# Turning the halves of h and x1 with transposing DMAs instead of TensorE

## The chip, the cores and the metric

The kernel runs on one core of one Trainium2 chip. The metric is the device time of one execution in microseconds. The runs shown of the kernel before are three, with a median of 574.37 us (573.91 to 574.47). The profile is of one further execution.

## The reference

One post-norm transformer layer on 2 x 1024 tokens of width 256, in float32 (the feed-forward weights are rounded to three levels per group of 64 first):

```python
x = layernorm(x + attention(x))          # 16 heads of 16, rotary positions, Wq Wk Wv Wo with biases
gate, up = split(x @ ternary(w_gate_up).T)   # 256 -> 2 x 1024
h = silu(gate) * up
hn = h * rsqrt(mean(h * h) + eps)
x = layernorm(x + hn @ ternary(w_proj).T)    # 1024 -> 256
```

The kernel keeps the precision of the feed-forward part by splitting each float32 operand into two float16 halves, a high one (the rounded value) and a low one (the rest), and multiplying both.

## The kernel before, in words

The program is written by hand, engine by engine: each engine has one instruction stream, and semaphores with fixed counts join them. There is no scheduler, so what stands first in a stream is done first. SP issues all DMAs of the kernel, from one stream.

The kernel has two stages. The first, attention with the quantizing of the weights beside it, runs up to about 449 us; the change does not touch it. The second goes over the 16 token tiles of 128 tokens (`tiles`, with the loop body `one(t, ...)` on each engine), three tiles deep: an engine's pass t works on several tiles at once.

What TensorE (PE) does in its pass t, in this order:

- `gate_up(t)`, L581: 16 matmuls of 512 columns. The transposed halves of x1 of tile t (`x1T`) are the stationary operand. The first 8 give the gate, the other 8 the up part, in four PSUM banks (`gu`).
- the transposes of the two halves of h of tile t-2, L598: 2 x 8 transposes of 128 x 128 into PSUM (`hTp`).
- `turn_x1(t+1)`, L562: 4 transposes of the two halves of x1 of tile t+1 into PSUM (`x1Tp`).
- `project_out(t+2)`, L569: the attention output projection of tile t+2, 2 float32 matmuls (the trace counts 4).
- the down projection of tile t-2, L610: 16 matmuls of 256 columns, first with the high half of h transposed (`hT[u][:, 0]`), then with the low one.

What VectorE (DVE) does in its pass t, in this order: z(t-3) = down + x1 (L894); x1(t+1) normalized (L898, waits for a reciprocal root from POOL); statistics of z; the high half of x1(t+1) (L906); the low half (L913); the product hid(t) = silu * up (L920, waits for ScalarE's silu and for `up`); the copy of the transposed x1(t+1) out of PSUM (L884); the low half of h of tile t-1 (L929); the output zo(t-3) (L934); y(t+2) from the output projection (L938), its statistics (L940, L943); and `normalize` of tile t+3 (L878).

ScalarE (ACT) makes silu(t) (L739), the high half of h of tile t-1 (L743), copies both transposed halves of h of tile t-2 out of PSUM (L734, twice), and sums the squares of hid(t) (L751). POOL makes the small reciprocal roots: L1080 for x1, L1086 for h, L1075 for the output. In the last passes DVE takes the copy of the low half (L926).

SP, in this stage, first spreads the last softmax reciprocals (`spread_reciprocals`: L401 a store, a wait for it, L406 a broadcast load of 512 KB), and then stores one output tile a pass (L450). All buffers of the stage come in pairs, taken by the parity of the tile (`u = t % 2`, `nu = 1 - u`).

Of the kernel before, what the change touches and what calls it, by code (L numbers as in the profile page):

```python
# [34 lines left out]
P = 128  # L35
N = B * S
NT = N // P
# [32 lines left out]
HALF = ST // 2  # L70
MROWS = 3
# [4 lines left out]
def layer(nc, x, x_t, w_qk, b_qk, w_v, b_v, w_o, b_o, w_gu, w_p, tables, eye, scratch, rden_scratch, out):  # L76
    with ExitStack() as ctx:
# [157 lines left out]
        hT_sb = [sem("hT_high_sb"), sem("hT_low_sb")]  # L235
        down, z_done, stats2 = sem("down"), sem("z_done"), sem("stats2")
# [93 lines left out]
        def _(sp):  # L330
# [117 lines left out]
            for t in range(NT):  # L448
                sp.wait_ge(zo_done, t + 1)
                sp.dma_start(out[t * P:(t + 1) * P, :], zo[t % 2]).then_inc(out_stored[t % 2], 16)  # L450
# [5 lines left out]
        def _(pe):  # L456
# [115 lines left out]
            def gate_up(t, u, c):  # L572

                if c == 0:
                    pe.wait_ge(x1T_sb, t + 1)
                    ge(pe, silu_done, t)
                if c == F // CH:
                    ge(pe, hid_done, t)
                for a in range(2):
                    for kt in range(KT):  # L580
                        mm = pe.matmul(gu[:, c * CH:(c + 1) * CH], x1T[u][:, a, kt, :], wguT[:, kt, c * CH:(c + 1) * CH],  # L581
                                       start=(a == 0 and kt == 0), stop=(a == 1 and kt == KT - 1))
                if c == F // CH - 1:
                    mm.then_inc(gate, 1)
                if c == 2 * F // CH - 1:
                    mm.then_inc(up, 1)

            def one(t, u, r):
# [4 lines left out]
                if exists(t - 2, NT):  # L593
                    for a in range(2):
                        ge(pe, hT_sb[a], t - 2)
                        pe.wait_ge((hh_done, hl_done)[a], t - 1)
                        for f in range(FT):
                            tr = pe.transpose(hTp[a][:, f * P:(f + 1) * P], hhl[u][:, a, f * P:(f + 1) * P], eyeh[:])  # L598
                        tr.then_inc(hT_ready, 1)
                if exists(t + 1, NT) and not begun:  # L600
                    turn_x1(t + 1, 1 - u)
                if exists(t + 2, NT) and not begun:
                    project_out(t + 2, u)
                if exists(t - 2, NT):
                    pe.wait_ge(x1T_sb, t + 2 if exists(t + 1, NT) else NT)
                    ge(pe, z_done, t - 2)
                    for a in range(2):
                        pe.wait_ge(hT_sb[a], t - 1)
                        for f in range(FT):
                            mm = pe.matmul(dp, hT[u][:, a, f, :], wpT[:, f, :],  # L610
                                           start=(a == 0 and f == 0), stop=(a == 1 and f == FT - 1))
                    mm.then_inc(down, 1)
# [56 lines left out]
        def _(act):  # L669
# [57 lines left out]
            def one(t, u, r):  # L727
                nu = 1 - u

                def copy_hT(a):  # L730
                    if exists(t - 2, NT):
                        act.wait_ge(hT_ready, 2 * (t - 2) + (a + 1))
                        ge(act, down, t - 3)
                        act.activation(hT[u][:, a].rearrange("p f t -> p (f t)"), hTp[a], ACT.Copy).then_inc(hT_sb[a], 1)  # L734
# [5 lines left out]
                if exists(t - 1, NT):  # L740
                    act.wait_ge(inv_done, t)
                    ge(act, hT_ready, 2 * (t - 2))
# [35 lines left out]
        def _(dve):  # L778
# [107 lines left out]
            def one(t, u, r):  # L886
# [16 lines left out]
                if exists(t + 1, NT):  # L903
                    dve.wait_ge(x1_done, t + 2)
                    ge(dve, x1T_ready, t)
# [15 lines left out]
                if exists(t + 1, NT) and not begun:  # L921
                    copy_x1T(t + 1, nu)
                if late(t) and exists(t - 2, NT):
                    dve.wait_ge(hT_ready, 2 * (t - 2) + 2)
                    dve.wait_ge(down, t - 3)
                    dve.tensor_copy(hT[u][:, 1].rearrange("p f t -> p (f t)"), hTp[1]).then_inc(hT_sb[1], 1)  # L926
                if exists(t - 1, NT):
                    dve.wait_ge(hh_done, t)
                    dve.scalar_tensor_tensor(out=hhl[nu][:, 1], in0=hid[nu], scalar=inv[:, nu:nu + 1], in1=hhl[nu][:, 0],  # L929
# [229 lines left out]
```

## Time and profile before

| | us |
|---|---|
| median of the runs | 574.37 |
| the profiled execution's own time | 573.86 |
| its span | 572.1 |
| PE busy | 544.4 (95%) |
| DVE busy | 478.0 (84%) |
| ACT busy | 416.2 (73%) |
| POOL busy | 210.6 (37%) |

The span is what lies between the first and last recorded instruction; the time of the execution is 1.76 us longer. The busy shares are over both stages. The chain of waits, followed back from the end, lies to 84% on PE. The change touches only the second stage, so what bounds that stage is read from its own stretch, about 449 us to the end.

### The profile page before, as it was taken

The page shows a single profiled execution, that of the slowest core. Times are in us where ns is not written, and L with a number is a line of the kernel's source. Part 1 is how long each engine was busy: PE and PEld are TensorE (multiplying, and loading weights), DVE is VectorE, ACT ScalarE, POOL GpSimd, SP SyncE. Part 2 cuts the span into 40 slices and gives each one's busy share as a digit, 9 for nine tenths or more (in the row PEclk, how much of TensorE's full clock was granted, in tenths as well). Part 3 has the DMA queues.
Part 4 walks back from the last instruction along what each step waited for, and adds up shares of the span by engine and source line. Part 5 has one row for each costly group of instructions (what it writes and reads, how often), then busy time and mean ns, then how long its engine had stood idle before and what let it go on. Part 6 is the DMA issues. An engine that isn't in the chain of part 4 may idle for free.

```text
span 572.1 us, 9445 instructions
## 1 busy us (share of the span) xinstructions
PE 544.4 (95%) x3156; PEld 219.8 (38%) x3156; DVE 478.0 (84%) x873; ACT 416.2 (73%) x726; POOL 210.6 (37%) x406
## 2 busy tenths in 40 slices
PE   8975999999999999999999999999999899999994
PEld 3343522333323333333333333333233366666654
DVE  3997999898998988989989889898834488888865
ACT  6444646878878788788787887887787666666672
POOL 0666601254343432533334425310621133333322
PEclk9997999999999999999999999999999999999999
DMA  8969604202302212023021130304100010000001
GB/s 279 354 156 239 158 16 152 63 7 61 66 6 61 44 28 62 7 61 65 9 60 40 31 63 6 62 8 99 33 7 11 13 32 21 19 20 20 20 18 38
DMA packets 25648, 36.00 MB, mean 63 GB/s; under 512 B 5504, under 2 KB 19200, under 8 KB 25600
## 3 DMA queue, kind: packets, MB, share of 16 engines
q1 hardware_dynamic: 25600, 35.41, 24.3%
q8 instruction: 25, 0.41, 0.3%
q14 instruction: 23, 0.19, 0.1%
HBM read 24.45 MB, written 8.52 MB: 58 GB/s over the span
## 4 chain that ended last, share of the span: by engine, by line
PE 84%; DVE 9%; issue 3%; ACT 2%; DMA 1%; POOL 1%; POOLq 0%; DVEq 0%; ACTq 0%; SPq 0%
PE psum L522 22%; PE psum L508 21%; PE psum L493 19%; PE psum L581 8%; PE psum L610 5%; PE psum L569 2%; PE psum L479 2%; PE psum L598 2%; DVE mx L825 2%; DVE resid L805 2%; DVE probs L805 1%; DMA stage<-nmT 1%; PE psum L469 1%; PE psum L460 1%; ACT probs L734 1%
## 5 line engine op out<-in xcount | busy, mean ns | idle before, releaser
L825 DVE TENSOR_REDUCE mx<-psum 128x1 f32<-128x512 f32 x512 | 320.3, 683 | 36.3 <-PE psum L493 34.4
L758 ACT ACTIVATE probs<-psum 128x512 f32<-128x512 f32 x512 | 273.8, 596 | 74.9 <-PE psum L508 73.5
L493 PE MATMUL psum<-stage 96*128 96x512 bf16 x512 | 192.1, 382 | 7.3 <-DVE mx L825 3.6
L508 PE MATMUL psum<-stage 99*128 99x512 bf16 x512 | 192.4, 382 | 1.8 <-ACT probs L758 1.6
L522 PE MATMUL psum<-probs,vst 128*32 128x512 f32 x1024 | 140.5, 605 | 0.0
L508 PEld LDWEIGHTS psum<-stage 99*128 99x128 bf16 x512 | 49.4, 97 | 149.8 <-ACT probs L758 94.3
L493 PEld LDWEIGHTS psum<-stage 96*128 96x128 bf16 x512 | 49.6, 98 | 70.8 <-DVE mx L825 38.8
L581 PE MATMUL psum<-wT,stage 128*128 128x512 bf16 x256 | 58.2, 379 | 1.4 <-ACT osb L718 0.8
L1046 POOL TENSOR_TENSOR tq<-tsign 128x512 bf16<-128x512 bf16 x12 | 13.9, 1156 | 73.3 <-ACT tsign L768 73.3
L522 PEld LDWEIGHTS psum<-probs,vst 128*32 128x32 f32 x1024 | 20.7, 108 | 45.4 <-ACT probs L758 33.8
L1078 POOL TENSOR_SCALAR ve<-mv 128x1 f32<-128x1 f32 x16 | 6.4, 401 | 85.1 <-DVE mv L943 85.1
L1009 POOL CAST negm<-nm 128x8 bf16<-128x8 f32 x32 | 6.1, 191 | 83.7 <-DVE nm L841 83.7
L739 ACT ACTIVATE stage<-psum 128x1024 f32<-128x1024 f32 x16 | 16.4, 1024 | 27.9 <-PE psum L581 27.9
L581 PEld LDWEIGHTS psum<-wT,stage 128*128 128x128 f16 x256 | 24.6, 98 | 31.1 <-issue 4.3
L610 PE MATMUL psum<-wT,probs 128*128 128x256 bf16 x256 | 30.6, 273 | 4.3 <-ACT probs L734 3.7
L920 DVE TENSOR_TENSOR stage<-stage,psum 128x1024 f32<-128x1024 f32 x16 | 19.5, 1221 | 16.3 <-PE psum L581 8.8
L469 PE MATMUL psum<-early,wqk 128*128 128x512 f32 x64 | 29.1, 609 | 3.3 <-DVE probs L805 2.6
L734 ACT ACTIVATE probs<-psum 128x1024 f16<-128x1024 f16 x29 | 28.2, 1020 | 3.8 <-PE psum L598 2.5
L610 PEld LDWEIGHTS psum<-wT,probs 128*128 128x128 f16 x256 | 24.6, 98 | 9.5 <-issue 3.6
L1027 POOL TENSOR_SCALAR gscale<-gsum 128x8 bf16<-128x8 f32 x12 | 2.8, 236 | 51.7 <-DVE gsum L834 51.7
L743 ACT ACTIVATE probs<-stage,inv 128x1024 f16<-128x1024 f32 x16 | 18.3, 1147 | 3.8 <-POOL inv L1086 3.8
L929 DVE SCALAR_TENSOR_TENSOR probs<-stage,inv,probs 128x1024 f16<-128x1024 f32 x16 | 20.4, 1276 | 0.0
(88 smaller groups left out, 561.3 us busy)
## 6 DMA issues: line engine op xcount, KB each, us to landing
stage<-qk_parts SPq DMA_DIRECT2D x32, 192.0 KB, 3.6
stage<-qk_parts SPq DMA_DIRECT2D x32, 128.0 KB, 4.0
qk_parts<-part SPq DMA_DIRECT2D x8, 384.0 KB, 5.0
qk_parts<-wT SPq DMA_DIRECT2D x8, 384.0 KB, 4.7
early<-x_t SPq DMA_DIRECT2D x4, 512.0 KB, 8.2
attn<-w_gu SPq DMA_DIRECT2D x1, 2048.0 KB, 14.1
stage<-qk_parts SPq DMA_DIRECT2D x32, 64.0 KB, 4.0
resid<-x SPq DMA_DIRECT2D x2, 1024.0 KB, 7.0
```

The lines of the kernel that those rows point to most:

```text
L469: mm = pe.matmul(projected[2 * a + e], wqk[:, a, kt, e * P:(e + 1) * P], xT[:, c, kt, :], start=(kt == 0), stop=(kt == KT - 1))
L493: pe.matmul(scores[turn_of(m)], qst[0:KROWS, kk, h, t * P:(t + 1) * P], kst[0:KROWS, kk, h, half * CH:(half + 1) * CH], start=True, stop=T ...
L508: pe.matmul(scoresT[bank_of(i, m)], kst[0:KROWS + MROWS, kk, h, key * P:(key + 1) * P], qst[0:KROWS + MROWS, kk, h, c * CH:(c + 1) * CH], ...
L522: mm = pe.matmul(pv[32 * g:32 * g + 32, :], vst[:, (k + d) % 2, key, h, :], probs[:, (4 * s + g) % 8, :], start=(key == 0), stop=(key == S ...
L581: mm = pe.matmul(gu[:, c * CH:(c + 1) * CH], x1T[u][:, a, kt, :], wguT[:, kt, c * CH:(c + 1) * CH], start=(a == 0 and kt == 0), stop=(a == ...
L610: mm = pe.matmul(dp, hT[u][:, a, f, :], wpT[:, f, :], start=(a == 0 and f == 0), stop=(a == 1 and f == FT - 1))
L734: act.activation(hT[u][:, a].rearrange("p f t -> p (f t)"), hTp[a], ACT.Copy).then_inc(hT_sb[a], 1)
L743: act.activation(hhl[nu][:, 0], hid[nu], ACT.Copy, scale=inv[:, nu:nu + 1]).then_inc(hh_done, 1)
L758: act.activation(probs[:, m % 8, :], scoresT[bank_of(i, m)], ACT.Exp, scale=SCALE).then_inc(exp_done, 1)
L825: dve.tensor_reduce(mx[:, h, c // 2, c % 2:c % 2 + 1], scores[turn_of(m)], AX_X, ALU.max).then_inc(sc_used, 1)
L920: dve.tensor_tensor(hid[u], silu, gu[:, F:2 * F], ALU.mult).then_inc(hid_done, 1)
L929: dve.scalar_tensor_tensor(out=hhl[nu][:, 1], in0=hid[nu], scalar=inv[:, nu:nu + 1], in1=hhl[nu][:, 0], op0=ALU.mult, op1=ALU.subtract).th ...
```

## The change

The transposes of both halves of h for tiles 0 to 13 (`BY_DMA` = 14), and of both halves of x1 for tiles 2 to 15, are taken from PE and issued as transposing DMAs from SP, from SBUF to SBUF. The copies out of PSUM that belonged to them, on ACT and DVE, go with them. A DMA for x1 carries both halves, 128 x 512 in float16 (128 KB). The halves of h have a DMA each, 128 x 1024 in float16 (256 KB). Tiles 14 and 15 of h, and tiles 0 and 1 of x1, stay with PE. The waits on the old copies become waits on the landing of the DMAs. The rest of each stream stays in its order. The diff, cut to its core:

```diff
@@ -68,6 +68,7 @@
...
 HALF = ST // 2
+BY_DMA = NT - 2
 MROWS = 3
...
@@ -233,6 +234,8 @@
...
         hT_sb = [sem("hT_high_sb"), sem("hT_low_sb")]
+        x1T_landed = [sem(f"x1T_landed{u}") for u in range(2)]
+        hT_landed = [[sem(f"hT_{name}_landed{u}") for u in range(2)] for name in ("high", "low")]
         down, z_done, stats2 = sem("down"), sem("z_done"), sem("stats2")
...
@@ -445,9 +448,28 @@
...
 
-            for t in range(NT):
-                sp.wait_ge(zo_done, t + 1)
-                sp.dma_start(out[t * P:(t + 1) * P, :], zo[t % 2]).then_inc(out_stored[t % 2], 16)
+            def turn_h(t, a):
+
+                sp.wait_ge((hh_done, hl_done)[a], t + 1)
+                ge(sp, down, t - 1)
+                sp.dma_start_transpose(hT[t % 2][:, a], hhl[t % 2][:, a]).then_inc(hT_landed[a][t % 2], 16)
+
+            def turn_x1(t):
+
+                sp.wait_ge(x1l_done, t + 1)
+                sp.wait_ge(up, t - 1)
+                sp.dma_start_transpose(x1T[t % 2].rearrange("p a k t -> p (a k) t"), x1hl[t % 2].rearrange("p a n -> p (a n)")
+                                       ).then_inc(x1T_landed[t % 2], 16)
+
+            for t in range(-2, NT):
+                if t + 4 < NT:
+                    turn_x1(t + 4)
+                if t + 2 < BY_DMA:
+                    for a in range(2):
+                        turn_h(t + 2, a)
+                if t >= 0:
+                    sp.wait_ge(zo_done, t + 1)
+                    sp.dma_start(out[t * P:(t + 1) * P, :], zo[t % 2]).then_inc(out_stored[t % 2], 16)
             for u in range(2):
...
@@ -572,7 +594,10 @@
...
                 if c == 0:
-                    pe.wait_ge(x1T_sb, t + 1)
+                    if t < 2:
+                        pe.wait_ge(x1T_sb, t + 1)
+                    else:
+                        pe.wait_ge(x1T_landed[u], 16 * (t // 2))
                     ge(pe, silu_done, t)
...
@@ -590,22 +615,22 @@
...
                         gate_up(t, u, c)
-                if exists(t - 2, NT):
+                if exists(t - 2, NT) and t - 2 >= BY_DMA:
                     for a in range(2):
-                        ge(pe, hT_sb[a], t - 2)
+                        ge(pe, hT_sb[a], t - 2 - BY_DMA)
                         pe.wait_ge((hh_done, hl_done)[a], t - 1)
...
                         tr.then_inc(hT_ready, 1)
-                if exists(t + 1, NT) and not begun:
-                    turn_x1(t + 1, 1 - u)
                 if exists(t + 2, NT) and not begun:
...
                 if exists(t - 2, NT):
-                    pe.wait_ge(x1T_sb, t + 2 if exists(t + 1, NT) else NT)
                     ge(pe, z_done, t - 2)
                     for a in range(2):
-                        pe.wait_ge(hT_sb[a], t - 1)
+                        if t - 2 < BY_DMA:
+                            pe.wait_ge(hT_landed[a][u], 16 * ((t - 2) // 2 + 1))
+                        else:
+                            pe.wait_ge(hT_sb[a], t - 1 - BY_DMA)
                         for f in range(FT):
...
@@ -728,8 +753,8 @@
...
                 def copy_hT(a):
-                    if exists(t - 2, NT):
-                        act.wait_ge(hT_ready, 2 * (t - 2) + (a + 1))
+                    if exists(t - 2, NT) and t - 2 >= BY_DMA:
+                        act.wait_ge(hT_ready, 2 * (t - 2 - BY_DMA) + (a + 1))
                         ge(act, down, t - 3)
...
@@ -739,7 +764,8 @@
...
                     act.wait_ge(inv_done, t)
-                    ge(act, hT_ready, 2 * (t - 2))
+                    if t - 3 >= 0:
+                        act.wait_ge(hT_landed[0][nu], 16 * ((t - 3) // 2 + 1))
                     act.activation(hhl[nu][:, 0], hid[nu], ACT.Copy, scale=inv[:, nu:nu + 1]).then_inc(hh_done, 1)
...
@@ -902,7 +928,10 @@
...
                     dve.wait_ge(x1_done, t + 2)
-                    ge(dve, x1T_ready, t)
+                    if t < 3:
+                        ge(dve, x1T_ready, t)
+                    else:
+                        dve.wait_ge(x1T_landed[nu], 16 * ((t - 1) // 2))
                     dve.tensor_scalar(x1hl[nu][:, 0], x1, UP, None, ALU.mult).then_inc(x1h_done, 1)
...
@@ -918,14 +947,16 @@
...
                     dve.tensor_tensor(hid[u], silu, gu[:, F:2 * F], ALU.mult).then_inc(hid_done, 1)
-                if exists(t + 1, NT) and not begun:
+                if exists(t + 1, NT) and t < 0:
                     copy_x1T(t + 1, nu)
-                if late(t) and exists(t - 2, NT):
-                    dve.wait_ge(hT_ready, 2 * (t - 2) + 2)
+                if exists(t - 2, NT) and t - 2 >= BY_DMA:
+                    dve.wait_ge(hT_ready, 2 * (t - 2 - BY_DMA) + 2)
                     dve.wait_ge(down, t - 3)
...
                     dve.wait_ge(hh_done, t)
+                    if t - 3 >= 0:
+                        dve.wait_ge(hT_landed[1][nu], 16 * ((t - 3) // 2 + 1))
                     dve.scalar_tensor_tensor(out=hhl[nu][:, 1], in0=hid[nu], scalar=inv[:, nu:nu + 1], in1=hhl[nu][:, 0],
```

On PE, two passes in the middle of the stage (tiles named in the code as t and t+1). L569, L610, L581, L598 and L562 are the output projection, the down projection, the gate and up matmuls, and the transposes of h and of x1. Before:

```order
L569 MATMUL psum<-wo,stage 128x256 x2
L610 MATMUL psum<-wT,probs 128x256 x16
L581 MATMUL psum<-wT,stage 128x512 x16
L598 MATMUL psum<-eyeh,probs 128x128 x16
L562 MATMUL psum<-eyeh,stage 128x128 x4
L569 MATMUL psum<-wo,stage 128x256 x2
L610 MATMUL psum<-wT,probs 128x256 x16
L581 MATMUL psum<-wT,stage 128x512 x16
L598 MATMUL psum<-eyeh,probs 128x128 x16
L562 MATMUL psum<-eyeh,stage 128x128 x4
```

After (the lines have moved: L591 is the output projection, L635 the down projection, L606 the gate and up matmuls):

```order
L591 MATMUL psum<-wo,stage 128x256 x2
L635 MATMUL psum<-wT,probs 128x256 x16
L606 MATMUL psum<-wT,stage 128x512 x16
L591 MATMUL psum<-wo,stage 128x256 x2
L635 MATMUL psum<-wT,probs 128x256 x16
L606 MATMUL psum<-wT,stage 128x512 x16
```

The 16 transposes of h and the 4 of x1 are gone from each pass, and what is left stands in the order it had.

On SP, the end of the stream, from the broadcast of the reciprocals on, with the semaphores that a row waits for. Before:

```order
L394 DMA attn<-osb 16x512 [waits o_ready]
L394 DMA attn<-osb 16x512
L395 DMA rsum<-osb 16x1x64
L401 DMA row_sums<-rinv 128x64 [waits rinv_ready]
L406 DMA early<-row_sums 128x1x1024 [waits rinv_stored]
L450 DMA out<-stage 128x256 [waits zo_done] x16
```

After (L461 is x1, L455 the halves of h, high and then low, L472 the store of an output tile):

```order
L404 DMA row_sums<-rinv 128x64 [waits rinv_ready]
L409 DMA early<-row_sums 128x1x1024 [waits rinv_stored]
L461 DMA_TRANSPOSE stage<-stage 128x4x128 [waits up,x1l_done]
L455 DMA_TRANSPOSE probs<-probs 128x8x128 [waits hh_done]
L455 DMA_TRANSPOSE probs<-probs 128x8x128 [waits hl_done]
L461 DMA_TRANSPOSE stage<-stage 128x4x128 [waits up,x1l_done]
L455 DMA_TRANSPOSE probs<-probs 128x8x128 [waits hh_done]
L455 DMA_TRANSPOSE probs<-probs 128x8x128 [waits hl_done]
L461 DMA_TRANSPOSE stage<-stage 128x4x128 [waits up,x1l_done]
L455 DMA_TRANSPOSE probs<-probs 128x8x128 [waits down,hh_done]
L455 DMA_TRANSPOSE probs<-probs 128x8x128 [waits down,hl_done]
L472 DMA out<-stage 128x256 [waits zo_done]
```

The first transposing DMA, that of x1 of tile 2, stands right behind the broadcast. From then on each token tile has x1 of one tile, the two halves of h of the tile two before it, and the output tile two before that.

## Rows read from the trace of the kernel before

**Rows 1.** Chain of waits, one pass and more of the second stage (start, us, what).

```profile
501.73 3.45 PE psum L581 x16
505.18 0.89 PE psum L598 x16
506.07 0.22 PE psum L562 x4
506.30 0.92 PE psum L569 x4
507.22 1.75 PE psum L610 x16
```

**Rows 2.** Timeline, PE and DVE, one pass (start, us, engine, line, what, count, idle before).

```profile
501.57 3.62 PE L581 MATMUL psum<-wT,stage 128*128 128x512 bf16 x16
...
503.41 0.41 DVE L898 TENSOR_SCALAR resid<-stage,mv,rs 128x256 f32<-128x256 f32 x1 [0.43 <-POOL rs L1080]
...
504.38 0.43 DVE L913 SCALAR_TENSOR_TENSOR stage<-resid,stage 128x256 f16<-128x256 f32 x1
...
505.29 1.22 DVE L920 TENSOR_TENSOR stage<-stage,psum 128x1024 f32<-128x1024 f32 x1 [0.48 <-PE psum L581]
...
506.43 0.42 DVE L884 COPY stage<-psum 128x512 f16<-128x512 f16 x1
506.76 1.27 DVE L929 SCALAR_TENSOR_TENSOR probs<-stage,inv,probs 128x1024 f16<-128x1024 f32 x1
...
509.26 0.18 DVE L943 BATCH_NORM_AGGREGATE mv<-st 128x2 f32<-128x6 f32 x1
...
510.65 0.41 DVE L898 TENSOR_SCALAR resid<-stage,mv,rs 128x256 f32<-128x256 f32 x1 [0.43 <-POOL rs L1080]
```

**Rows 3.** DMA issues of the page (count, KB each, median us from issue to landing).

```profile
attn<-osb SPq DMA_DIRECT2D x64, 32.0 KB, 2.0
...
out<-stage SPq DMA_DIRECT2D x16, 128.0 KB, 1.7
```

**Rows 4.** Timeline of SP, three broadcast loads; landings of L394 issued between 389 and 400.

```profile
389.56 1.90 SPq L406 DMA_DIRECT2D early<-row_sums  x3
...
DMA to landing us min/median/max: 2.9/5.8/8.6
```

**Rows 5.** Timeline, start of the second stage, SP, DVE and PE.

```profile
455.17 0.42 DVE L913 SCALAR_TENSOR_TENSOR stage<-resid,stage 128x256 f16<-128x256 f32 x1
...
455.60 0.67 SPq L406 DMA_DIRECT2D early<-row_sums  x1
...
455.88 1.08 PE L569 MATMUL psum<-wo,stage 128*128 128x256 f32 x4
...
457.12 3.63 PE L581 MATMUL psum<-wT,stage 128*128 128x512 bf16 x16 [0.15 <-DVE stage L884]
```

**Rows 6.** Stretches of it (from:to, length, engines' busy time, clock, DMA share, GB/s).

```profile
458.00:460.00 2.00, 2.00 (x11) 0.94 (x10) 1.62 (x5) 0.94 (x1) 0.49 (x2) 1.00 0.54 139
460.00:462.00 2.00, 1.85 (x24) 1.33 (x23) 1.40 (x4) 0.64 (x2) 1.24 (x3) 1.00 0.21 53
```

**Rows 7.** Stretches in the first stage where the granted clock fell and rose.

```profile
48.00:51.00 3.00, 1.13 (x3) 0.95 (x4) 2.90 (x4) 0.82 (x2) 2.25 (x2) 0.56 1.01 220
...
54.00:57.00 3.00, 3.00 (x12) 2.21 (x11) 2.15 (x4) 1.47 (x2) 3.00 (x3) 0.80 1.00 276
```

**Rows 8.** Timeline of PE ahead of and in those stretches.

```profile
46.18 0.61 PE L493 MATMUL psum<-stage 96*128 96x512 bf16 x2 [2.86 <-DMA stage<-qk_parts]
49.87 0.61 PE L493 MATMUL psum<-stage 96*128 96x512 bf16 x1 [3.09 <-DVE mx L825]
```

**Rows 9.** Timeline, hid of tile 3, then hid of tile 15 and what follows it.

```profile
469.11 1.22 DVE L920 TENSOR_TENSOR stage<-stage,psum 128x1024 f32<-128x1024 f32 x1 [1.03 <-PE psum L581]
...
555.80 1.22 DVE L920 TENSOR_TENSOR stage<-stage,psum 128x1024 f32<-128x1024 f32 x1 [2.35 <-PE psum L581]
...
559.58 1.15 ACT L743 ACTIVATE probs<-stage,inv 128x1024 f16<-128x1024 f32 x1 [1.35 <-POOL inv L1086]
```

## The prediction

> **What bounds the kernel now.** I read the chain of waits first. In the second stage it never leaves PE: gate and up 3.45 us, transposes of h 0.89, of x1 0.22, output projection 0.92, down projection 1.75, and then the next pass [rows 1]. Their sum is 7.23 us, and a pass takes 7.24 (hid of tile 3 starts at 469.11, of tile 15 at 555.80, 12 passes apart [rows 9]). So PE is full and sets the pace there.
>
> The timeline of DVE comes second, because DVE is nearly full too. I follow it from one x1 (L898) to the next, 503.41 to 510.65 [rows 2]: x1 to the end of its low half (L913) 1.40 us; a wait of 0.48 for PE's up part; hid (L920) to the copy of x1T (L884) 1.14; that copy to the low half of h (L929) 0.33; from there to the end of the statistics of y (L943) 2.68; from that to the next x1 1.21, which holds POOL's reciprocal root. The last wait stays whatever PE does. Without the 0.48 and the 0.33, DVE needs 1.40 + 1.14 + 2.68 + 1.21 = 6.43 us a pass.
>
> **What the change takes away.** PE loses 0.89 + 0.22 us a pass and would need 3.45 + 0.92 + 1.75 = 6.12. ACT loses two copies and DVE one. ACT's cost nothing before, as PE hid them, so they bring nothing themselves. DVE's 6.43 is over PE's 6.12: the next bound is DVE, and a pass saves 7.24 - 6.43 = 0.81 us as long as the DMAs keep up.
>
> **What it adds: the wait for x1.** The DMA of x1 can't start before the low half is done, and gate and up of that tile can't start before it has landed. Call the time between L. From the start of gate and up to hid takes 505.29 - 501.57 = 3.72 us [rows 2]. In a pass set by DVE the low half ends just where hid starts, so hid of the next tile but one starts no earlier than 6.43 + L + 3.72 after this one. That is two passes: a pass is at least (10.15 + L) / 2. DVE's 6.43 holds up to L = 2.71; at L = 4.33 a pass is back at 7.24.
>
> No row shows a transposing DMA, so L is bounded by plain ones. From below: the output tile, with the same 128 KB, lands 1.7 us after its issue [rows 3]. Above: 32 KB from SBUF to SBUF take 2.0 us [rows 3]; a block of 128 x 128 in float16 is also 32 KB, and x1 has four. One after another they would take 8.0. I take 2.0 to 2.7, near the 1.7 of the row with the same bytes; within that the value doesn't matter, since DVE covers it.
>
> **The wait for h.** The low half is done 1.14 + 1.27 = 2.41 us after hid starts. The down projection needs it at L + 3.45 + 0.92 + 0.87 after the same point, 7.2 us at L = 2.0. That leaves 4.8 us for 256 KB, and 5 us for the high half, which is wanted 0.87 earlier but is ready before the low one is begun. Both cost nothing. The cover goes if they take over twice what a plain 128 KB takes. SP issues in the order in which the data come (x1, high, low, output), so no wait there holds up something that is ready; behind the wait for the low half stands the output store, which DVE wants back two passes later.
>
> **The start.** Here the change costs. x1 of tile 2 is ready at 455.59, but SP issues the 512 KB of the reciprocals first and is free at 456.27 [rows 5]. These bytes run until 460.8 (139 GB/s, then 53 for 2 us, which is 0.76 us at the former rate [rows 6]). A DMA behind such a load can wait for it: of the two moves of 32 KB issued after three such loads at 389.56, the slower landed in 8.6 us [rows 4], where the median is 2.0 [rows 3]. So x1 of tile 2 lands between 456.27 + 1.7 = 458.0 (not held up) and 460.8 + 1.7 = 462.5. I take 461.8, where before gate and up of tile 2 began at 457.12.
>
> PE then has nothing to do from about 457.0 (the end of L569, which no longer waits for x1) to 461.8. In the first stage PE had two short matmuls between idle stretches of 2.86 and 3.09 us [rows 8], and the granted clock fell to its lower level: 0.56 on average in 48 to 51 us [rows 7]. From 49.87 PE was at work again, and the 0.80 of 54 to 57 put the rise at 55.2. I take the same here: 5.3 us at 1.2 GHz do the work of 2.66, so 2.66 us are lost.
>
> **The sum.** Hid of tile 2 starts at 461.8 + 3.72 + 2.66 = 468.2. Hid of tile 3 comes 6.1 later (a DVE pass without an output, which isn't there yet: 0.33 less), at 474.3, against 469.11: 5.2 us lost. Twelve passes of 6.43 give 551.5 for tile 15, against 555.80: 4.3 us gained. What follows is as before: tiles 14 and 15 stay with PE, and the high half of tile 15 at 559.58 waits for the reciprocal root that follows its hid [rows 9], not for a copy that went. So the profiled execution's 573.86 becomes 569.5. It lies 0.5 under the median of the runs; I predict 570.0.
>
> **Rivals.**
>
> *Slow landing.* If L is longer, passes grow with half of it. The 4.3 us are used up at 6.43 + 4.3 / 12 = 6.79 a pass, so L = 3.43 decides. At L = 4 a pass is 7.08 and the time 570.0 + 12 x 0.65 = 577.8; at 5 it is 583.8. For it: a transposing DMA has more to do than a plain one, and the bound of 8.0 lies far beyond. Against it: 128 KB land in 1.7.
>
> *The DMAs are too slow in sum.* A pass needs 640 KB turned, 20 blocks of 128 x 128. If each took the 2.0 us of the 32 KB row and they followed each other, a pass would be 40 us, and the time about 570 + 12 x 33.6, some 970. Against it: 512 KB ran at 139 GB/s here [rows 6], and at that rate 640 KB take 4.7 us.
> The Trainium skill's page "VectorE: DVE Perf Modes", section "The three transpose paths", gives 1309 ns for a 128 x 128 bf16 block through the DMA crossbar and 390 on TensorE; 20 such in a row would be 26 us a pass, an estimate by that page, and the time some 800. The trace's own number for TensorE, 0.89 us for 16 blocks or 56 ns each [rows 1], is far under the page's, so I read both of the page's figures as one block alone, latency included.
>
> *A free start.* If x1 of tile 2 isn't held up by the load, it lands at 458.0, PE idles 1 us, and hid of tile 3 starts at 468.0 (458.1 + 6.12 + 3.72): 1.1 us earlier than before instead of 5.2 later. The time is 570.0 - 6.3 = 563.7. If it is held up but the clock stays, it is 567.3.
>
> *Middling landing.* L of 2.7 to 3.4: a pass of 6.43 to 6.79, the time 570 to 574.
>
> **How the numbers follow.** The forecast (L under 2.7, start held up, with or without the clock's fall) has 0.46, the free start 0.10, the middling landing 0.12 (half of it within 0.2% of before), slow landing 0.24, too slow in sum 0.08. About 0.2%, or 1.1 us, is what can be told from no change. So faster 0.62, same 0.06, slower 0.32. The range goes from 562, a free start with L small and passes a little under 6.43, to 585, slow landing with L = 5.2; beyond it lie the DMAs too slow in sum, the slowest landings and passes set by PE's 6.12. The likeliest case alone runs from 566 to 571.
>
> **What would show it.** From hid to hid a pass should take 6.43 us, without a wait of DVE for PE there. A transposing DMA of x1 should land under 2.7 us after its issue, those of h under 4.8. At the start, gate and up of tile 2 should begin near 461.8, ended by the DMA, with a granted clock near 0.5 for some 5 us after it. I am wrong if PE waits for x1 in the middle of the stage (then L is over 2.7, and the pass says by how much), if it waits for a half of h ahead of the down projection, or if SP is still busy with one DMA when the data of the next are there.

## The result: 571.8 us, a gain of 0.3% where 0.8% was forecast

The changed kernel takes 571.77 us (median of 20 runs, 568.88 to 574.47), the kernel before 573.86 in 20 runs beside it (572.25 to 574.47). The ratio is 0.9968, with a 95% interval of 0.9954 to 0.9983, so the gain is small but clear of the noise. The forecast was 570.0 us. The profiled execution took 571.04 us, its span is 569.2.

I follow hid (L949 now) through the second stage, as [rows 9] did for before. Every kernel is read the same way. The columns are the median of the runs, and from the timeline of the one profiled run the time from hid of tile 0 to hid of tile 3 ("start") and from there to hid of tile 15 ("12 passes").

| kernel | us | start | 12 passes |
|---|---|---|---|
| before | 573.86 | 18.22 | 86.69 |
| after | 571.77 | 24.39 | 77.78 |
| e1: x1 of tile 2 on PE | 569.26 | 22.65 | 78.72 |
| e2: load behind x1 of tile 2 and h of tile 0 | 569.27 | 22.68 | 78.75 |
| e3: only h by DMA | 574.19 | 18.52 | 85.13 |
| e4: only x1 by DMA | 578.36 | 25.37 | 84.15 |
| e5: 26 spare matmuls in the gap | 574.44 | 24.57 | 78.95 |
| e5b: 8 float32 matmuls in the gap | 569.27 | 21.97 | 79.35 |
| e6: h by DMA, x1 on PE, copied by ACT | 560.81 | 16.59 | 75.56 |
| e7: load behind x1 of tile 3 too | 565.78 | 17.18 | 80.39 |
| e8: a spare DMA ahead of each x1 | 581.71 | 24.42 | 89.89 |
| e9: e6 with the load at its old place | 565.76 | 20.72 | 75.57 |
| e10: e6 with x1 copied by DVE | 565.70 | 17.09 | 78.97 |

So the passes of after gained 8.9 us, and its start gave back 6.2.

The profiled run need not be the median one: that of e1 took 573.16 us, the longest of its ten. Two things outside these columns differ between the profiled runs. Hid of tile 0 starts between 449.27 us (e8) and 451.86 (e1). And from hid of tile 15 to the end of the execution it is 17.7 to 18.1 us in before, after, e2, e4, e5b and e7, but 19.0 to 19.9 in the other seven. In those seven the granted clock fell to 0.5 around PE's wait for ACT's copy of h near the end (the last tiles of h stay with PE and ACT), and what stands behind the wait took longer. In e6, for one:

```profile
547.59 3.06 PE L630 MATMUL psum<-wT,probs 128*128 128x256 bf16 x16 [2.56 <-ACT probs L754]
```

After has the same wait of 2.56 us, up to 558.88; there the clock stayed, and the down projection took 1.91. So a difference of 1 or 2 us between two medians says little by itself, and the text goes by the start and the passes.

**The start.** The timeline of after, with SP's, PE's and DVE's rows that answer to [rows 5] (columns as there):

```profile
455.75 0.67 SPq L409 DMA_DIRECT2D early<-row_sums  x1
456.85 1.33 SPq L461 DMA_TRANSPOSE stage<-stage  x1
...
462.97 6.30 PE L606 MATMUL psum<-wT,stage 128*128 128x512 bf16 x16 [7.34 <-DMA stage<-stage]
...
469.38 1.22 DVE L949 TENSOR_TENSOR stage<-stage,psum 128x1024 f32<-128x1024 f32 x1 [7.82 <-PE psum L606]
...
475.44 1.22 DVE L949 TENSOR_TENSOR stage<-stage,psum 128x1024 f32<-128x1024 f32 x1
```

PE idles 7.34 us until x1 of tile 2 has landed, 6.1 us after its issue; its gate and up then take 6.30 us instead of 3.63. The clock shows why, in stretches of after as in [rows 7] (PEclk is the third number from the end):

```profile
456.00:459.00 3.00, 0.00 (x0) 0.00 (x0) 2.86 (x5) 1.76 (x3) 0.00 (x0) 0.86 1.35 113
459.00:462.00 3.00, 0.00 (x0) 0.00 (x0) 1.72 (x5) 0.00 (x0) 1.72 (x4) 0.50 0.60 108
...
465.00:468.00 3.00, 3.00 (x8) 1.06 (x7) 0.00 (x0) 1.40 (x2) 0.00 (x0) 0.50 0.01 0
468.00:471.00 3.00, 3.00 (x19) 2.13 (x18) 1.62 (x2) 1.03 (x2) 0.00 (x0) 0.93 0.41 77
```

It fell to its lower level, 1.2 GHz, while PE had nothing to do, and was back only in the last stretch, after some 5.4 us of work.

**A clean pass.** The timeline of after, one pass from x1 to x1, which answers to [rows 2]:

```profile
507.11 0.41 DVE L924 TENSOR_SCALAR resid<-stage,mv,rs 128x256 f32<-128x256 f32 x1 [0.42 <-POOL rs L1111]
...
508.09 0.43 DVE L942 SCALAR_TENSOR_TENSOR stage<-resid,stage 128x256 f16<-128x256 f32 x1
...
508.43 1.21 DVE L949 TENSOR_TENSOR stage<-stage,psum 128x1024 f32<-128x1024 f32 x1
508.54 1.20 SPq L461 DMA_TRANSPOSE stage<-stage  x1
...
509.56 1.28 DVE L960 SCALAR_TENSOR_TENSOR probs<-stage,inv,probs 128x1024 f16<-128x1024 f32 x1
...
510.99 3.63 PE L606 MATMUL psum<-wT,stage 128*128 128x512 bf16 x16
...
513.45 0.41 DVE L924 TENSOR_SCALAR resid<-stage,mv,rs 128x256 f32<-128x256 f32 x1 [0.42 <-POOL rs L1111]
```

The pass is 6.34 us, and DVE waits in it for POOL's root alone: no wait for PE ahead of hid, no copy of x1T behind it. Of [rows 1] nothing is left on such a pass; the chain of waits of after goes along DVE and POOL's root there, and only where x1 lands late does it go through the DMA and PE:

```profile
488.23 3.75 DMA stage<-stage
...
492.02 3.64 PE psum L606 x16
...
502.10 0.91 DVE stage L949
...
503.23 1.28 DVE probs L960
```

**Landings.** The page's DMA issues of after, to be read against [rows 3] (count, median us from issue to landing):

```profile
probs<-probs SPq DMA_TRANSPOSE x28, 3.2
...
stage<-stage SPq DMA_TRANSPOSE x14, 2.4
```

The halves of h land in 3.2 us, x1 in 2.4. But three of x1's 14 landings behind the first are late: 4.1 us for tile 3 (issued at 462.7), 3.7 at 488.2, 3.1 at 527.5. Here is the second of these in the timeline of after:

```profile
488.23 1.20 SPq L461 DMA_TRANSPOSE stage<-stage  x1
...
492.02 3.63 PE L606 MATMUL psum<-wT,stage 128*128 128x512 bf16 x16 [1.43 <-DMA stage<-stage]
...
495.75 1.22 DVE L949 TENSOR_TENSOR stage<-stage,psum 128x1024 f32<-128x1024 f32 x1 [0.89 <-PE psum L606]
```

And here is what the DMA engines moved in those 4 us (488 to 492, 40 slices of 0.1 us):

```profile
GB/s 0 0 0 0 0 0 0 0 0 0 0 82 164 0 97 192 200 205 210 182 90 29 8 10 15 8 8 10 10 8 10 21 0 0 33 131 195 207 207 220
...
q8 instruction: 1, 0.02, 1.8%
q14 instruction: 1, 0.01, 0.8%
```

In a clean pass (508 to 512) the same row has a sharp end:

```profile
GB/s 0 0 0 0 0 0 0 0 0 0 0 0 0 0 0 0 0 77 210 215 225 218 205 133 29 0 0 0 0 0 49 202 218 223 207 220 230 195 207 202
```

Two packets of queues that fetch instructions run at 489.1 and 489.2, right ahead of x1's bytes. These then flow as always, 0.7 us at some 200 GB/s, but a rest runs on for 1.1 us at 8 to 29 GB/s, which is about what one of 16 engines has of 200 (12.5). The longer of the two fetches takes 1.8% of 16 engines' 4 us, which is 1.15 us of one engine, about as long as the rest. That the two share an engine is an inference; the rows don't name the engine.

### The profile page after: what moved, and what is told of

Same layout as the page of the kernel before. It is cut to its first block, busy times and chain, and to the rows that moved or that the text cites. A ratio compares the mean times of both kernels' runs of the same rounds, so it can differ in the third digit from the quotient of the medians.

```text
span 569.2 us, 8858 instructions
## 1 busy us (share of the span) xinstructions
PE 532.0 (93%) x2876; PEld 204.7 (36%) x2876; DVE 472.0 (83%) x858; ACT 392.4 (69%) x699; POOL 209.9 (37%) x406
## 4 chain that ended last, share of the span: by engine, by line
PE 72%; DVE 15%; issue 5%; DMA 4%; POOL 2%; ACT 2%; DVEq 0%; SPq 0%; POOLq 0%; ACTq 0%
PE psum L544 22%; PE psum L530 21%; PE psum L515 19%; PE psum L606 3%; DMA stage<-stage 3%; DVE probs L960 2%; PE psum L501 2%; DVE mx L851 2%; DVE resid L831 2%; DVE probs L831 1%; DVE stage L949 1%; DMA stage<-nmT 1%; POOL rs L1111 1%; DVE st L971 1%; DVE st L928 1%
## 5 line engine op out<-in xcount | busy, mean ns | idle before, releaser
L606 PE MATMUL psum<-wT,stage 128*128 128x512 bf16 x256 | 61.0, 392 | 12.7 <-DMA stage<-stage 11.2
L606 PEld LDWEIGHTS psum<-wT,stage 128*128 128x128 f16 x256 | 24.5, 100 | 47.0 <-DMA stage<-stage 14.7
L949 DVE TENSOR_TENSOR stage<-stage,psum 128x1024 f32<-128x1024 f32 x16 | 19.5, 1217 | 19.5 <-PE psum L606 11.6
L635 PE MATMUL psum<-wT,probs 128*128 128x256 bf16 x256 | 30.6, 273 | 3.3 <-ACT probs L759 3.3
L635 PEld LDWEIGHTS psum<-wT,probs 128*128 128x128 f16 x256 | 24.9, 98 | 8.3 <-issue 3.6
L777 ACT ACTIVATE stage<-stage 128x1024 bf16<-128x1024 f32 x16 | 16.9, 1057 | 11.2 <-DVE stage L949 11.2
```

The lines of the kernel that those rows point to most:

```text
L635: mm = pe.matmul(dp, hT[u][:, a, f, :], wpT[:, f, :], start=(a == 0 and f == 0), stop=(a == 1 and f == FT - 1))
L949: dve.tensor_tensor(hid[u], silu, gu[:, F:2 * F], ALU.mult).then_inc(hid_done, 1)
```

## The experiments

What there was to tell apart: is the loss at the start the load ahead of x1, or x1's landing as such, and how much of it is the clock; and in the passes, is it x1's landing that leaves no room, h's DMAs in the same queue, or the copies that went. The ratios are to the kernel before, run beside each of them (medians of 573.19 to 573.60); a time "under after" is against its 571.77.

**e1: x1 of tile 2 stays with PE and DVE's copy, as the tiles 0 and 1.**

```diff
-                if t + 4 < NT:
+                if 3 <= t + 4 < NT:
                     turn_x1(t + 4)
...
+                if t == 1:
+                    turn_x1(t + 1, 1 - u)
```

> x1 of tile 2 goes back to PE and DVE, the other 13 tiles of x1 and all of h stay with the DMAs. Theory A (the gain went at the start: x1 of tile 2 lies behind the 512 KB load, and PE's clock falls in the gap): gate and up of tile 2 begin near 457.1 us instead of 463.0, no fall of the clock, hid of tile 3 near 468 instead of 475.4, the time 7 us under the changed kernel's 571.8, so 564 to 566. Rival B (the gain went into slow landings of x1 in the middle passes): the start gains, but the next x1, that of tile 3, takes the same place behind the load; then at most 1 to 2 us, 570 to 571.

Measured: 569.26 us (565.53 to 573.16), ratio 0.9921 (0.9898 to 0.9945): 2.5 under after, about a third of the 7 that were expected, and 3 over the expected time. The timeline of PE (of the longest of the ten runs) says where much of the rest is:

```profile
465.13 1.47 PE L637 MATMUL psum<-wT,probs 128*128 128x256 bf16 x8 [2.56 <-DMA probs<-probs]
...
467.48 1.89 PE L637 MATMUL psum<-wT,probs 128*128 128x256 bf16 x8 [0.88 <-DMA probs<-probs]
```

With x1 out of the way the next in SP's stream stand behind the load, the halves of h of tile 0: the first down projection waits for each of them. PE idles again, the clock falls, and the gate and up that follow take 4.81 us. The wait had only moved on. (This run's end is one of the seven long ones.)

**e2: the load of 512 KB is issued behind x1 of tile 2 and h of tile 0.**

```diff
+                if last < B * KT:
+                    load_reciprocals(first, last)
...
+                if t == -2:
+                    load_reciprocals(B * KT - 1, B * KT)
```

> The 512 KB broadcast of the reciprocals is issued behind the DMAs of x1 of tile 2 and of h of tile 0 instead of ahead of them; nothing else moves. Theory A (held up by the load): x1 of tile 2 lands 2.4 us after its issue, not 6.1; gate and up of tile 2 begin near 458.3 and hid of tile 3 near 468.5; the time is 564 to 566. Rival C (the first transposing DMA is slow by itself): x1 of tile 2 still lands after 6 us, the time stays within 1 us of 571.8.

Measured: 569.27 us (568.28 to 571.47), ratio 0.9935 (0.9913 to 0.9957), 3 over the expected. The timeline:

```profile
457.48 5.06 PE L613 MATMUL psum<-wT,stage 128*128 128x512 bf16 x16 [2.78 <-DMA stage<-stage]
459.39 0.67 SPq L414 DMA_DIRECT2D early<-row_sums  x1
460.66 1.43 SPq L466 DMA_TRANSPOSE stage<-stage  x1
...
467.95 4.74 PE L613 MATMUL psum<-wT,stage 128*128 128x512 bf16 x15 [2.80 <-DMA stage<-stage]
```

x1 of tile 2 now lands 2.5 us after its issue, so the 6.1 of after was the load. But x1 of tile 3 is issued behind the load here and lands in 6.8; and with a gap of 2.8 us the clock fell here, twice: gate and up take 5.06 and 4.74. The expected time counted one victim of the load, x1 of tile 2; with the load moved on, the DMA next behind it was the victim.

**e7: the load behind x1 of tile 3 as well.** The edit is that of e2 with `t == -1`, ahead of h of tile 1.

> As the run with the load behind x1 of tile 2 and h of tile 0, but the load also stands behind x1 of tile 3. Theory A: x1 of tiles 2 and 3 and h of tile 0 all land in 2.4 to 3.3 us; hid of tile 3 near 468 to 469 (a little more if the clock falls in the gap of some 2.8 us ahead of gate and up of tile 2), so 5 to 7 us under the changed kernel: 565 to 567. Rival (what a DMA waits for is not the load): landings stay at 4 us or more at the start and the time at 569.

Measured: 565.78 us (564.41 to 567.42), ratio 0.9871 (0.9849 to 0.9893), as expected. PE's timeline:

```profile
457.43 3.63 PE L613 MATMUL psum<-wT,stage 128*128 128x512 bf16 x16 [2.80 <-DMA stage<-stage]
...
469.62 1.91 PE L642 MATMUL psum<-wT,probs 128*128 128x256 bf16 x16 [1.64 <-DMA probs<-probs]
```

The start is 17.18 us, 7.2 less than in after and 1.0 less than before. h of tile 1 is now the one behind the load and costs 1.64 in the first of the 12 passes. These are 2.6 us longer than in after, with two late landings of x1 (3.7 and 3.8 us) besides. The same idle 2.8 us as in e2 did not bring the clock down here.

**e5 and e5b: the clock by itself.** PE gets matmuls with no use in its gap, nothing else is moved. e5 has 26 of 512 columns in bfloat16, e5b 8 in float32 (the trace counts 16).

```diff
+                if t == 1:
+                    for _ in range(8):
+                        pe.matmul(bank(4), osb[:, 0:P], osb[:], start=True, stop=True)
```

> 26 matmuls of 512 columns, whose result nobody reads, fill PE's gap ahead of gate and up of tile 2; everything else is the changed kernel. Theory A (of the loss at the start the clock's fall is a part of its own): the granted clock stays at 1.0, gate and up of tile 2 still begin when x1 lands, near 463 us, but take 3.6 us instead of 6.3; hid of tile 3 near 472.8 instead of 475.4; the time 2 to 3 us under the changed kernel's. Rival (the fall costs nothing, since another wait follows): no change within 1 us.

> The changed kernel with 8 float32 matmuls, whose result is not used, put on TensorE into its gap at the start, while it waits for x1 of tile 2. Nothing else is moved. Theory: half of the loss at the start is the clock, which falls in the gap; with TensorE at work there gate and up of tile 2 take 3.6 us instead of 6.3, hid of tile 3 starts 2 to 3 us earlier, and the time is 2 to 3 us under the changed kernel's 571.8, so 569 to 570. Rival: the clock falls all the same or what it costs is hidden behind VectorE, and the time stays within 1 us of 571.8. A late landing of x1 at the start would hide the answer in the time; then the stretch of gate and up alone tells it.

e5 took 574.44 us (572.26 to 577.35), ratio 1.0024 (1.0007 to 1.0041), where 2 to 3 us under after were expected, and it does not answer the question: its filling of 5.8 us was too short. The timeline of e5:

```profile
457.66 0.66 SPq L409 DMA_DIRECT2D early<-row_sums  x1
...
464.80 5.07 PE L606 MATMUL psum<-wT,stage 128*128 128x512 bf16 x16 [3.13 <-DMA stage<-stage]
```

The load itself was issued at 457.66, 1.9 us later than in after, with an instruction fetch at 455 while the store ahead of it was under way; PE was done with its filling 3.13 us too early, and the clock fell all the same. e5b took 569.27 (567.66 to 570.79), ratio 0.9928 (0.9907 to 0.995), 2.5 under after, as expected. Its timeline, and under it its clock:

```profile
454.04 7.03 PE L629 MATMUL psum<-osb 128*128 128x512 f32 x16
...
461.80 3.63 PE L606 MATMUL psum<-wT,stage 128*128 128x512 bf16 x16 [0.72 <-DMA stage<-stage]
```

```profile
459.00:462.00 3.00, 2.27 (x6) 0.68 (x5) 1.06 (x3) 0.00 (x0) 0.72 (x2) 1.00 0.86 131
```

x1 lands as late as in after (6.3 us), but gate and up take 3.63 instead of 6.30. So of the 6.2 us that after's start gives back, 2.7 are the clock; the start in the table is 2.4 shorter, as x1 landed 0.2 later behind its issue.

**e3: only h by DMA.** x1 goes back to PE and DVE as it was (bank 7, ahead of the output projection).

```diff
-                if t + 4 < NT:
-                    turn_x1(t + 4)
...
+                if exists(t + 1, NT) and not begun:
+                    turn_x1(t + 1, 1 - u)
...
+                    pe.wait_ge(x1T_sb, t + 2 if exists(t + 1, NT) else NT)
```

> x1 is turned on PE and copied by DVE as before for all tiles; only the halves of h of tiles 0 to 13 go by DMA. Theory A: no wait for x1's landing and no gap at the start, but DVE has its copy back: a pass of 6.33 + 0.33 = 6.66 us against PE's 6.34; hid of tile 3 near 468, of tile 15 near 548 against 553.2; the time 566 to 567, with less spread from run to run, as nothing on the path waits for a DMA. Rival B (the landings of h bind as well): passes near 7 us and a time over 570.

Measured: 574.19 us (572.36 to 579.34), ratio 1.0021 (1.0 to 1.0043), 7 us over the expected. A pass takes 7.09, though PE has 0.89 less to do. The timeline of e3 names the new wait:

```profile
505.59 0.42 DVE L900 COPY stage<-psum 128x512 f16<-128x512 f16 x1
...
506.06 1.92 PE L625 MATMUL psum<-wT,probs 128*128 128x256 bf16 x16 [0.57 <-DVE stage L900]
```

The down projection writes the bank in which x1T lies until DVE has copied it, behind hid. The transposes of h had stood ahead of it and covered that wait. The expected rival has the right number (passes near 7 us, over 570) but not the cause: in these passes PE waits for this copy 12 times and for no landing of h. With x1 left as it was, h's part brings nothing.

**e4: only x1 by DMA.** The DMAs of h are left out and PE, ACT and DVE have h's transposes and copies back.

```diff
-                if t + 2 < BY_DMA:
-                    for a in range(2):
-                        turn_h(t + 2, a)
```

> The halves of h are turned on PE and copied by ACT as before; only x1 of tiles 2 to 15 goes by DMA. Theory A: the start costs as in the changed kernel (x1 of tile 2 at 6 us, clock at half), and a pass is PE's 3.45 + 0.89 + 0.92 + 1.75 = 7.01 us: hid of tile 15 near 560, the time 578 to 580, slower than before by 4 to 6 us. x1 still lands in 2.4 us, now and then in over 3 without any DMA of h in the queue. Rival D (the long landings come from the DMAs of h in the same queue): x1 lands in 2.4 us in every pass.

Measured: 578.36 us (576.75 to 579.01), ratio 1.0083 (1.0061 to 1.0106), as expected. Two gate-and-up groups of PE, one pass apart, 7.01 us:

```profile
500.65 3.40 PE L595 MATMUL psum<-wT,stage 128*128 128x512 bf16 x15
...
507.66 2.54 PE L595 MATMUL psum<-wT,stage 128*128 128x512 bf16 x11
```

That is PE's 7.23 without x1's 0.22: PE sets the pass, x1's part earns 2.5 us in 12 passes and the start costs 7. x1 lands in 2.4 us, as it does with h's DMAs in the queue, so these do not hold it up. One landing is late, 3.3 us at 489.6, next to fetches at 488 and 491.

**e8: a spare transposing DMA of x1's size ahead of each x1.** It makes x1's landing later. SP is held longer by it too, but PE waits for no half of h.

```diff
+                sp.dma_start_transpose(spare[t % 2].rearrange("p (k t) -> p k t", t=P), x1hl[t % 2].rearrange("p a n -> p (a n)")
+                                       ).then_inc(spare_landed[t % 2], 16)
                 sp.dma_start_transpose(x1T[t % 2].rearrange("p a k t -> p (a k) t"), x1hl[t % 2].rearrange("p a n -> p (a n)")
```

> A spare transposing DMA of the same 128 KB, to a place that nobody reads, stands ahead of each DMA of x1, so x1 lands about 1.2 to 1.3 us later. Theory A (x1's landing is at the edge of being covered, and each two passes hold one landing): a pass becomes (10.05 + 3.7) / 2 = 6.9 us against 6.33 to 6.48, so over 12 passes 5 to 7 us more than the changed kernel: 577 to 579. Rival (DVE's 6.33 has room for it): under 2 us more.

Measured: 581.71 us (580.21 to 584.17), ratio 1.0147 (1.0117 to 1.0178), some 3 us over the expected. One wait of PE in the timeline:

```profile
504.92 1.20 SPq L464 DMA_TRANSPOSE spare<-stage  x1
...
508.74 1.47 PE L612 MATMUL psum<-wT,stage 128*128 128x512 bf16 x6 [1.72 <-DMA stage<-stage]
```

From the end of the low half (504.89) to PE's start are 3.85 us. The prediction's formula gives (10.15 + 3.85) / 2 = 7.0 a pass; clean passes come in pairs of 6.34 and 7.68, 7.01 on average. The mechanism holds with its slope of one half. What lies above it are three long passes (10.41, 7.59 in a place of 6.34, and 9.01, hid to hid). The first two go with x1 landings of 4.0 and 3.8 us where 2.5 is the rule. In the first and the third the clock fell as well: PE had idled 2.85 and 1.95 us, and gate and up took 5.31 us in both, at a granted clock of 0.57 on average (493 to 497 and 558 to 562 us). The third:

```profile
558.15 5.31 PE L612 MATMUL psum<-wT,stage 128*128 128x512 bf16 x16 [1.95 <-DMA stage<-stage]
```

**e6: h by DMA, x1 on PE, into a bank of its own, copied by ACT.** What e3 showed, mended: x1 is turned behind the output projection into bank 4, so the down projection waits for no copy; ACT, which has lost h's copies, makes the copy; the load stands behind h of tile 0.

```diff
-        x1Tp, dp = bank(7).bitcast(F16)[:, 0:2 * D], bank(7)[:, D:2 * D]
+        x1Tp, dp = [bank(n).bitcast(F16)[:, 0:2 * D] for n in (7, 4)], bank(7)[:, D:2 * D]
...
                 if exists(t + 2, NT) and not begun:
                     project_out(t + 2, u)
+                if exists(t + 1, NT) and not begun:
+                    turn_x1(t + 1, 1 - u)
...
+                    act.wait_ge(x1T_ready, t + 2)
+                    act.wait_ge(up, t)
+                    act.activation(x1T[nu].rearrange("p a k t -> p (a k t)"), x1Tp[1], ACT.Copy).then_inc(x1T_sb, 1)
```

> Halves of h of tiles 0 to 13 by DMA; x1 of all tiles turned on PE, from tile 2 on into a PSUM bank that the transposes of h left free, ahead of the down projection and behind the output projection, and copied by ACT instead of DVE; the 512 KB load is issued behind the DMAs of h of tile 0. Theory A: no wait for a landing is on the path; PE needs 3.45 + 0.92 + 0.22 + 1.75 = 6.34 us a pass and DVE 6.33; hid of tile 3 near 467.5, of tile 15 near 543.6, the time 561 to 563, with no more spread than before. Rival (DMAs of h bind too, or ACT's copy stands on the path as DVE's did): passes of 6.6 to 7.1 and a time of 565 to 572.

Measured: 560.81 us (560.53 to 561.23), ratio 0.9784 (0.9767 to 0.98). It beats both kernels, as expected. One pass of its timeline:

```profile
498.31 1.21 DVE L945 TENSOR_TENSOR stage<-stage,psum 128x1024 f32<-128x1024 f32 x1
498.45 0.40 PE L580 MATMUL psum<-eyeh,stage 128*128 128x128 f16 x4
...
499.06 0.58 ACT L769 ACTIVATE stage<-psum 128x512 f16<-128x512 f16 x1
...
500.43 3.62 PE L599 MATMUL psum<-wT,stage 128*128 128x512 bf16 x16
...
504.64 1.21 DVE L945 TENSOR_TENSOR stage<-stage,psum 128x1024 f32<-128x1024 f32 x1
```

x1T is copied at 499.64 (499.06 + 0.58), 0.8 us before PE gets to it: the room that the DMA did not have. The chain of waits goes along DVE and POOL's root at 6.33 a pass, as in after; PE's sum is 6.34, so both are full. There are fetches in this run too, at 480 and 481 for one, with a half of h landing in 4.2 us; but from the moment that half is ready to the matmuls that read it there are 6.2 us (479.89 to 486.05), and the pass stays at 6.34.

**e9 and e10: e6 taken apart.** e9 puts the load back ahead of h of tile 0, e10 gives the copy of x1 back to DVE, from bank 4.

> The kernel that ran in 560.8 us (x1 turned on TensorE into a bank of its own and copied by ScalarE, h by DMAs), with one thing put back: the 512 KB load of the reciprocals is issued ahead of the halves of h of tile 0 again, as in the changed kernel. Theory: the loss at the start belongs to the load, whoever stands behind it; now h of tile 0 lands some 7.5 us after its issue, the first down projection waits, TensorE idles and its clock falls, and hid of tile 3 starts 3 to 6 us later than with the load behind: 564 to 567 us, the passes after it unchanged at 6.3 us. Rival: the load did no harm to h, which has slack, and the gain was x1 alone; then the time is within 1 us of 560.8.

> The kernel that ran in 560.8 us, with x1's copy out of PSUM done by VectorE again, from the bank of its own. It tells the bank from the copy's engine. Theory: VectorE sets the pass, and the copy costs it 0.33 us more (the prediction's term for that copy): passes of 6.66 instead of 6.33, some 4 us over 13 passes, about 565 us. Rival 1: the bank was all, the copy fits in VectorE's waits, and the time stays within 1 us of 560.8. Rival 2: TensorE's wait for the copy ahead of the down projection was not the shared bank's, and the passes are 7.1 us as where h alone went to DMAs: about 571 to 574 us.

e9: 565.76 us (565.2 to 566.53), ratio 0.9866 (0.985 to 0.9883), 5.0 over e6, as expected. The wait in its timeline:

```profile
463.89 3.41 PE L627 MATMUL psum<-wT,probs 128*128 128x256 bf16 x16 [2.61 <-DMA probs<-probs]
```

It takes 3.41 us where it takes 1.91 at the full clock, so the clock fell here too.

e10: 565.70 us (565.37 to 566.2), ratio 0.9865 (0.985 to 0.9881), 4.9 over e6. The passes are 6.66, as expected: DVE's copy stands on the path that sets the pass and costs its 0.33. In its timeline, hid, the copy, hid:

```profile
500.95 1.21 DVE L941 TENSOR_TENSOR stage<-stage,psum 128x1024 f32<-128x1024 f32 x1
...
502.08 0.42 DVE L905 COPY stage<-psum 128x512 f16<-128x512 f16 x1
...
507.61 1.21 DVE L941 TENSOR_TENSOR stage<-stage,psum 128x1024 f32<-128x1024 f32 x1
```

PE no longer waits for that copy ahead of the down projection, so the bank and the place of x1's transposes are what freed e3's 7.09, and ACT's copy the last 0.33.

## Why the prediction was wrong, step by step

- **What bounds the stage next.** Right: DVE. Its pass was put at 6.43 us and is 6.33. The end of x1's low half was added up to the start of hid, but hid starts 0.09 before that end (508.43 against 508.52). In 12 passes that is 1.2 us in the forecast's favour, and it made up for two thirds of what the late landings cost (two points below): luck.
- **The formula for x1.** Right: two passes last from hid to the low half's end, L, and 3.72. At 488 L is 492.02 - 488.19 = 3.83, which asks for 13.97 us for two passes; they took 13.96 (481.79 to 495.75). e8 shows it in every second pass.
- **"Within that the value doesn't matter, since DVE covers it".** This is the step whose mechanism failed. With a pass of 6.33, DVE covers L up to 2 x 6.33 - 10.14 = 2.52 (10.14 is 6.33 + 0.09 + 3.72), not 2.71, and the L of a clean pass is 510.99 - 508.52 = 2.47. The forecast had 0 to 0.7 us to spare; there are 0.05. And L was taken as one number where it varies: the landings of 3.7 and 3.1, late by 1.3 and 0.7, made their pairs of passes 1.3 and 0.7 longer than two of 6.33 (6.65 and 7.31; 6.33 and 7.02), so the lateness fell on the time in full. PE's wait for x1 in the middle of the stage, the first sign of being wrong, came: six times behind 470 us, 3.8 us in all. The 12 passes took 77.78 us, 1.8 over 12 x 6.33 and 0.6 over the forecast's 12 x 6.43 = 77.16.
- **The start.** Right in kind, each piece: x1 was held up by the load, PE idled, the clock fell and cost 2.67 (2.66 said), hid of tile 3 came 6.06 after tile 2 (6.1). The term that was mis-sized, and the largest miss of the sum, is x1's landing: gate and up of tile 2 began at 462.97, not 461.8, behind even the upper bound of 462.5. The bound ended the load at 460.8, as if the 53 GB/s of 460 to 462 had run at the earlier rate; a finer row of before still has bytes of it behind 461:

```profile
461.00:461.50 0.50, 0.50 (x12) 0.46 (x9) 0.47 (x2) 0.06 (x1) 0.41 (x1) 1.00 0.07 16
```

  And 461.8 leaves x1 only 1.0 us from 460.8, where the bound gave it 1.7. All of this stage lay 0.16 later in this run besides.
- **h costs nothing.** Right in the passes: PE waits for no half of h in after, not even for one that landed in 4.8 us (issued at 511.2). Another sign of being wrong did come, SP being busy when data are there: the high half is ready at 509.27 and issued at 509.84, behind x1's 1.20 us. It cost nothing, as h had 2 us to spare. It was the load that could make h late too, in e1, e7 and e9, where x1 was not there to wait first.
- **The sum.** 569.5 was said for the profiled execution. Start 1.0 more (24.39 less 18.22, against 5.2), passes 0.6 more, the stage begun 0.16 later, the end 0.24 shorter (17.82 from hid of tile 15 against 18.06): 571.0. So of the 1.5 us that are missing 1.0 belong to the start and 0.6 to the passes. Against a gain of 4.3 us two errors of 1.0 and 0.6 weigh much, since the gain was the difference of 9.5 in the passes and 5.2 at the start. The 0.5 that was added for the median came from three runs; over 20 the median of before is the profiled run's own 573.86, while that of after lies 0.7 above its profiled one. The runs of after spread over 5.6 us, where those of before spread over 2.2. Late landings that differ in number from run to run would do it, and so would a fall of the clock at the end, which after's profiled run did not have and seven others did. Only profiled runs show either, so that stays open.
- **The rivals.** Slow landing and DMAs too slow in sum fell: 2.4 and 3.2 us. Of the page "VectorE: DVE Perf Modes" of the Trainium skill, section "The three transpose paths", the 1309 ns a block would make 5.2 us of x1's four and 10.5 of a half of h, an estimate by that page; the trace has 2.4 and 3.2 from issue to landing, so its figure is no price per block here. The free start fell with x1's 6.1. The time lies in the range of the middling landing, but not by its way: no clean L was over 2.5.

What is shown and what is not: the load's part, the clock's, the missing room for x1 and the price of x1's copy each have a run. That the fetches cause the late landings is not shown. All three late landings of after behind the first have a fetch between issue and landing (at 464, 489 and 528), as have that of e4 and those of e5b (4.0, 3.7 and 3.1 us, with fetches at 485, 506 and 526). A fetch of after at 541.6, with x1 under way from 540.9, delayed nothing; x1's bytes begin some 1.2 us behind the issue, at about 542.1, and that fetch of 8 KB was over by then. So the times of after agree with a fetch that delays the bytes it overlaps. In e4 x1's bytes were there by 491.5 as usual and the landing was late all the same, with a fetch at 491.5, at their end. No run moved the fetches alone.
The Trainium skill's page "Runtime: NRT & Kernel Launch", section "Instruction fetch mechanics", says that an engine's sequencer fetches its next block of instructions over a DMA queue of its own while the current one runs, and that the cost is mostly hidden. The trace has such queues (q8 and q14); whether their cost is hidden for the instructions no run here tells, and if they are the cause, it is not hidden for a DMA without room.

## What to carry to other kernels

Before a piece of work is given to a DMA, count from the moment its data are ready to the moment its consumer could start, with the landing's late cases and not its median: h had 2 us more than its landing takes and cost nothing, x1 had 0.05 and paid for each disturbance. A large load that nobody waits for yet belongs behind the small DMAs that someone does, and moving only the first of these out of its way hands the wait to the next. When work leaves the engine that set the pace, look at which wait it had covered (e3), and give what is left to the engine that has become free (e6).

## What the runs showed of the hardware that was not expected

- A transposing DMA holds SP for 1.20 us (x1, 128 x 512) or 1.26 (a half of h, 128 x 1024) at its issue, where the store of an output tile holds it for 0.57; and x1's bytes begin to move only about 1.2 us after the issue's start (509.7 against 508.54).
- Doubling the bytes of such a DMA from 128 to 256 KB took the landing from 2.4 to 3.2 us only.
- Around an instruction fetch a landing can be 0.7 to 1.7 us late although the fetch is one packet or two: in the landing shown, most of the bytes are there in time, and a trickle at some 10 GB/s runs on. That the fetch is the cause is not shown.
- An idle PE of 2.8 us ended with gate and up taking 5.06 us in e2 and 3.63 in e7, and a wait of 2.56 us at the end brought the clock down in e6 and not in after. So the same gap does not always bring it down.
